# Taking 24 products of ones out of an eight-core kernel of linear attention and experts

### Which function is being tuned?

```python
x = x + attn_a(_layernorm(x))   # decayed linear attention, ternary weights, 16 heads, chunks of 128
x = x + ffn(_layernorm(x))      # 8 experts, 2 chosen per token, GELU, then out_w
x = x + attn_b(_layernorm(x))   # causal linear attention with product features
x = x + ffn(_layernorm(x))      # the same weights as before
```

```python
expert_out = gelu(einsum('bsh,ehd->ebsd', x, expert_w) + expert_b)
combined = einsum('bse,ebsd->bsd', gates, expert_out)
out = einsum('bsd,df->bsf', combined, out_w) + out_b
```

### What was edited?

A `fill(16)` ahead of `inter(1)` and two `keep_array(4)` around the scores of u = 7 are taken out of TensorE's list. Nothing else changes.

```diff
             scores(1)
             project(4)
-            fill(16)
             inter(1)
             heads(1)
             turn_x(0)
...
             mix_out(4)
             experts(5, 3)
-            keep_array(4)
             scores(7)
             turn_b(3)
             inter(7)
-            keep_array(4)
             project_k(3)
             state_b(2)
             turn_x(6)
```

### What did one profiled run look like?

How to read it: one execution, slowest core, us unless ns; L and a number is a source line. 1 busy time by engine, 2 the same in 40 slices (tenths; PEclk the granted TensorE clock), 3 DMA queues, 4 the chain that set the end, 5 groups by cost and what they waited for, 6 DMA issues and landing times.

```text
span 199.6 us, 4567 instructions; the slowest of 8 cores (196.6 to 199.6 us)
## 1 busy us (share of the span) xinstructions
PE 180.1 (90%) x1626; PEld 157.9 (79%) x1626; DVE 138.5 (69%) x382; ACT 104.1 (52%) x259; POOL 60.3 (30%) x97
## 2 busy tenths in 40 slices
PE   4696989969999998999999999999999987887894
PEld 3696878869879787898889788888887976786683
DVE  5696947587599887968669769576896657144362
ACT  2079496737686564674572751645446455313240
POOL 1023785977264214070460340141040201002000
PEclk9999999988999999999999999999999999999699
DMA  5899950000000000000000000000000000000000
GB/s 164 245 319 351 246 175 0 3 30 2 0 0 3 0 0 5 1 6 0 3 0 3 0 2 3 0 0 3 0 5 0 2 0 3 0 0 0 3 0 26
DMA packets 4365, 7.99 MB, mean 40 GB/s; under 512 B 756, under 2 KB 2296, under 8 KB 4088
## 3 DMA queue, kind: packets, MB, share of 16 engines
q1 hardware_dynamic: 4344, 7.72, 12.7%
HBM read 7.58 MB, written 0.13 MB: 39 GB/s over the span
## 4 chain that ended last, share of the span: by engine, by line
PE 62%; issue 10%; DVE 4%; ACT 2%; POOL 1%; POOLq 0%; ACTq 0%; DVEq 0%
PE EX L1190 25%; PE KB L1238 7%; PE TA L1097 4%; PE EX L1071 4%; PE TF L1216 3%; PE GB L1025 2%; PE TF L970 2%; PE TA L1136 2%; PE TA L1082 2%; DVE wout_f L1676 1%; PE TA L1116 1%; PE KB L1025 1%; PE TF L1205 1%; PE KB L1232 1%; PE TF L1166 1%
## 5 line engine op out<-in xcount | busy, mean ns | idle before, releaser
L1676 DVE SCALAR_TENSOR_TENSOR wout_f<-hb,gates,wout_f 128x256 f32<-128x256 f32 (+1 forms) x64 | 30.7, 481 | 6.9 <-ACT wout_f L675 4.3
L1190 PE MATMUL EX<-we_hi,x_hi 128*128 128x512 f32 (+1 forms) x72 | 30.0, 416 | 0.0
L1190 PE MATMUL EX<-we_hi,x_lo 128*128 128x512 f32 (+1 forms) x72 | 29.0, 402 | 0.0
L1190 PE MATMUL EX<-we_lo,x_hi 128*128 128x512 f32 (+1 forms) x72 | 28.9, 402 | 0.0
L666 ACT ACTIVATE hb<-EX 128x512 f32<-128x512 f32 x35 | 20.8, 596 | 12.8 <-PE EX L1190 12.8
L409 POOL TENSOR_TENSOR rs_b<-var_b,mhalf 128x1 f32<-128x1 f32 x8 | 5.2, 652 | 37.7 <-DVE var_b L1706 37.7
L1190 PEld LDWEIGHTS EX<-we_hi,x_lo 128*128 128x128 f32 x72 | 13.9, 193 | 3.2
L1190 PEld LDWEIGHTS EX<-we_hi,x_hi 128*128 128x128 f32 x72 | 14.0, 194 | 3.0 <-ACT hb L666 0.7
L1238 PE MATMUL KB<-wb_hi,h_hi 128*128 128x256 f32 x50 | 15.1, 301 | 1.1 <-DVE we_f L1714 1.0
L1190 PEld LDWEIGHTS EX<-we_lo,x_hi 128*128 128x128 f32 x72 | 14.0, 194 | 2.1
L1238 PE MATMUL KB<-wb_lo,h_hi 128*128 128x256 f32 x50 | 14.0, 280 | 0.0
(11 more groups left out here) (289 smaller groups left out, 509.4 us busy)
## 6 DMA issues: line engine op xcount, KB each, us to landing
we_f<-in_wexp SPq DMA_DIRECT2D x2, 1024.0 KB, 13.1
xs<-in_x SPq DMA_DIRECT2D x1, 896.0 KB, 9.2
wqkv_f<-in_wqkv SPq DMA_DIRECT2D x2, 384.0 KB, 4.3
sbd<-in_wlast SPq DMA_DIRECT2D x2, 256.0 KB, 8.2
kT<-in_wlast SPq DMA_DIRECT2D x2, 256.0 KB, 8.5
c<-in_cst SPq DMA_DIRECT2D x1, 330.0 KB, 6.8
wproj_f<-in_wproj SPq DMA_DIRECT2D x1, 256.0 KB, 7.0
bd<-in_bdiag SPq DMA_DIRECT2D x1, 256.0 KB, 12.2
```

The lines of the kernel that those rows point to most:

```text
L1190: last = pe.matmul(to, h[:, P * k:P * k + P], w[:, k, columns], start=(k == 0 and i == 0), stop=(k == KH - 1 and i == 2))
L1676: dve.scalar_tensor_tensor(out=acc[:, e % 2, n], in0=hb[:, g, D * (e % 2):D * (e % 2) + D][:, n], scalar=gates[:, e:e + 1], in1=acc[:, (e ...
```

### How long did it take before?

| | |
|---|---|
| time, median of 3 runs | 201.26 us (201.1 to 201.43) |
| the profiled execution | time 201.37 us, span 199.6 us on core 4 |
| TensorE busy | 180.1 us (90%) |
| VectorE, ScalarE, GpSimd busy | 138.5, 104.1, 60.3 us |
| chain of waits through TensorE | 62% of the span |
| the 32 records of `fill(16)` on that chain, core 4 | 4.08 us |
| each `keep_array(4)` on that chain, core 4 | 0.89 us, 8 records |

### What was predicted before the run?

The prediction took TensorE, working in order, to bound the kernel: 201.3 us, less 0.4 us for removed products, plus 1.5 us for a clock drop, gives 202.4 us, range 200.5 to 204.2 us.

### Did it help?

New time over old: 1.0088, so slower.

| | before | after |
|---|---|---|
| time, median | 201.43 us (13 runs) | 203.31 us (13 runs) |
| ratio after to before | | 1.0088, 95% interval 1.0063 to 1.0113 |
| the profiled execution | time 201.37 us, span 199.6 us | time 202.88 us, span 201.1 us |
| TensorE busy | 180.1 us | 177.2 us |
| cores with a clock below 1.00 between 49 and 60 us | 0 of 8 | 7 of 8 |

A forecast was written before the change was run, and what follows sets the result against it.

The forecast's parts named there:

- The sixteen products cost a core only when its clock is already halved, so the slowest core gains 0.3 us: Ahead of the second tile's first router product: no cost at full clock; core 1 spans 199.3 us, core 4 199.6 us.
- the early halving: Granted clock fell to 0.50 at 43 us on core 4, after TensorE idled 1.5 us before 41.6 us.
- the 1.45 us: Claimed cost of the sixteen products to core 4: its router product starts at 52.35 us, core 5's at 50.90 us.
- The eight later products bring 0.1 to 0.2 us: Beside the scores of u = 7: scores and project_k wait for GELU and h_lo, so at most that comes off.
- Waits of 1.1, 1.4 and 0.8 us open between 44.5 and 51 us: TensorE's expected idle times, of about these lengths, once the sixteen products are gone.
- A fall of 3.4 us in the dense expert products costs 1.7 us: After the first removal, a clock drop of that length and cost, expected on most cores.
- the sum: Forecast time after both removals and a clock drop: 201.3 - 0.4 + 1.5 = 202.4 us.
- the early and the late fall: Clock drops before the change: on core 4 to 0.50 at 43 us, and again near 186 us.
- Waits of 0.7 and 0.9 us open beside the later scores: TensorE's expected idle times between 131 and 135 us once the eight later products are gone.

### Why was the prediction right in its direction, and what its terms missed?

The change took out 24 products of ones, sixteen ahead of the second tile's inter product and eight beside later scores. The kernel became slower by 0.88% (0.63% to 1.13%), a median of 203.3 us against 201.4 us; 202.4 us had been forecast.

The main cause is TensorE's clock during the first tile's expert products. Without the sixteen products TensorE sat idle for 1.7 to 2.4 us behind the second tile's heads, waiting ahead of the transposes of `turn_x(0)`, and then on 7 of 8 cores the granted clock went from full (2.4 GHz) to half (1.2 GHz). On six of them the stage from the router to the next tile's `turn_x` took 10.3 to 10.6 us, where it takes 7.55 us at full clock: 2.8 to 3.1 us lost. The eighth core, with a wait of 1.72 us in the same place, kept its clock and needed 7.55 us. The Trainium skill, "TensorE: Matmul & The Clock Gate", in its section "Wait — 56ns, not 53.3ns?", gives a distance between the starts of products of 512 columns of 426.7 ns at half clock and 215.7 ns at full clock. The trace agrees on the first with 0.43 us; on the second it shows 0.23 us, and the measurement holds here.

Runs bear this out from both sides. With the sixteen products alone taken out the ratio was 1.010; with all 24 out but 7 put back behind the heads, where the wait was, it was 0.999 and no core lost its clock there; with 5 put back ahead of the inter product instead it was 1.012. The ratio of the run with the eight later ones alone out was 0.9999.

- *The sixteen products cost a core only when its clock is already halved, so the slowest core gains 0.3 us.* Right in kind. From the second tile's scores to the router a core at full clock went from 9.16 to 9.08 us (core 1). For a core with the early halving the forecast had 1.45 us, and core 2 gained 0.91 us: the 1.45 us compared the times of the router on two cores, and the projection ahead of the products stays slow at half clock whether or not they follow.
- *The eight later products bring 0.1 to 0.2 us.* On every core the scores came 0.08 or 0.09 us earlier behind the experts, `project_k` not at all: VectorE's h_lo holds it as before. Nothing of it reached the time.
- *Waits of 1.1, 1.4 and 0.8 us open between 44.5 and 51 us.* Measured on core 1: 1.3, 1.7 and 0.3 us. The middle one ended with a GpSimd memset (L437 in the kernel; the trace names L440, which raises the same semaphore right behind it) that `turn_x(0)` also waits for and that stands in GpSimd's list behind the decayed keys; ScalarE's normalization, of which the forecast spoke, had ended 0.4 us before.
- *A fall of 3.4 us in the dense expert products costs 1.7 us*, of which the sum took 1.5 us and gave no reason for the smaller figure. This term was mis-sized and is the step that failed. A mean clock of 0.69 over the 11 us from 49 to 60 us is (1 - 0.69) x 2 x 11 = 6.8 us at half clock, twice the length, and it cost 3.0 us on core 2. Only core 4 had the short form: a mean of 0.84, and 60.41 - 51.32 = 9.09 us for the stage, 1.5 us lost. The long form is no rule: with the sixteen products alone taken out, two of 8 cores had it in one profiled execution and four in another. The forecast's length is that of the early and the late fall in the kernel before.
- *Waits of 0.7 and 0.9 us open beside the later scores.* They came to 0.73 and 1.05 us, and the clock stayed full behind them on every core.

Core 2, the slowest of the profiled execution, lost less than 3.0 us: its span went from 199.3 to 201.1 us, since it won back 0.9 us ahead of the router and its scores of the second tile came 0.3 us earlier. So part of the forecast's nearness is luck: a loss set 1.5 us too low was offset by gains set too low. Core 1, which had no early fall, lost 2.95 us in the stage, and its span still grew by only 1.4 us, as its scores came 1.3 us earlier; such differences stand between the cores of one execution too (41.29 and 42.76 us on cores 2 and 1 before the change), and no run explains them. No run explains why six cores instead of four had a lowered clock near 187 us after the change, but it doesn't carry the loss: with the sixteen out but the eight in 5 and 6 cores had it, with only the eight out 6, with 12 put back in the waits 7, and with 7 put back behind the heads 3, and those last three kernels all took the time of before.

### What carries over to other kernels?

Products that nothing reads are not free to remove because nothing reads them: look at the wait that opens in their place, and at what dense work follows it. Place such products inside the wait that they are to fill; here 7 in the right place did what 16 ahead of it did, 5 that filled only the wait before it did not, and 8 others, near waits of 0.7 and 1.05 us, did nothing. With eight cores and the slowest one counting, count how many cores keep their clock, since one that keeps it says little.

### What was unexpected of the hardware?

The halving can outlast the wait by far: behind a wait of 1.7 to 2.4 us, TensorE stayed at half clock for about 6.8 us on six cores, though it was busy for nearly all of them (3.88 of 4.00 us from 51 to 55 us and 3.00 of 3.00 us from 55 to 58 us on core 2). On core 2 it also began only between 51 and 52 us, when the long wait had been over since 49.2 us.

The same waits don't bring the same clock. With 5 products put back ahead of the inter product, two cores of one execution, each with waits of 1.8 and 0.3 us at nearly the same place, came out at mean clocks of 0.69 and 1.00 over the 11 us from 49 us. Nor does it take the longest waits: with the sixteen products alone taken out, one core fell to a mean of 0.84 there behind waits of 0.95 and 0.76 us. And in the kernel before, every core waited 1.4 to 1.5 us ahead of the second tile's scores, and four of 8 lost their clock behind it. What decides is not shown by these runs.
